# Graph attention and routed experts: strips of rows 64p+s, and constant products in the last steps and in front of the plan

## What was changed

A strip s is no longer the rows 128s to 128s+127 but the rows 64p+s, with p the partition. So one partition's rows of eight strips lie side by side in x (8 KB), and those of four strips side by side in the table (4160 B), while the rows of adj of one strip lie 64 rows (2 MB) apart. The numbers of the rows (`token_no`) follow. The constant products in front of `fold` and `tail_scores` now stand in every step up to 63, those at the end of a step in every step up to 62, and 30 more stand between `totals` and `plan_rows`.

```diff
+        x_strips = x.rearrange("(p s) d -> p s d", p=P)
+        adj_strips = adj.rearrange("(p s) c -> p s c", p=P)
+        table_strips = table[0:N, :].rearrange("(p s) d -> p s d", p=P)
...
-                sp.dma_start(x_sb[:, bass.ds(g * GROUP, GROUP), :],
-                             x[bass.ds(g * GROUP * P, GROUP * P), :].rearrange("(r p) d -> p r d", p=P)
+                sp.dma_start(x_sb[:, bass.ds(g * GROUP, GROUP), :], x_strips[:, bass.ds(g * GROUP, GROUP), :]
                              ).then_inc(xg_in[par], 16)
...
-                sp.dma_start(raw_all[:, b * 2 * C:(b + 1) * 2 * C], adj[bass.ds(t * P, P), h * 2 * C:(h + 1) * 2 * C]).then_inc(raw_in[b], 16)
+                sp.dma_start(raw_all[:, b * 2 * C:(b + 1) * 2 * C], adj_strips[:, bass.ds(t, 1), h * 2 * C:(h + 1) * 2 * C].rearrange("p o c -> p (o c)")).then_inc(raw_in[b], 16)
...
-            pool.iota(token_no[:, :], [[P, NS]], base=0, channel_multiplier=1,
+            pool.iota(token_no[:, :], [[1, NS]], base=0, channel_multiplier=NS,
...
-                pool.dma_start(table[bass.ds((g * GROUP + r) * P, CHUNK * P), :].rearrange("(r p) d -> p r d", p=P),
+                pool.dma_start(table_strips[:, bass.ds(g * GROUP + r, CHUNK), :],
                                table_rows_sb[par][:, r:r + CHUNK, :]).then_inc(tab_out[par], 16)
...
             def step(u, par, do):
-                if do.ahead:
+                if do.attend:
                     keep_busy(u, par, 2)
                 if do.search:
                     fold(u + LAG, par, 0)
-                if do.ahead:
+                if do.attend:
                     keep_busy(u, par, 4)
...
-                if do.ahead:
+                if do.fetch:
                     keep_busy(u + 1, 1 - par, 9)
...
             totals(0)
+            keep_busy(NS, 0, 30)
             plan_rows(0)
```

More of the change, by code:

```diff
@@ L111, in gat_moe @@
         w1_sb = x_flat[:, E * D:E * D + E * (DH * H + 1)].rearrange("p (e n) -> p e n", e=E)
+        x_strips = x.rearrange("(p s) d -> p s d", p=P)
+        adj_strips = adj.rearrange("(p s) c -> p s c", p=P)
+        adj_columns = adj.rearrange("(p s) (c b) -> p s c b", p=P, b=NS)
+        table_strips = table[0:N, :].rearrange("(p s) d -> p s d", p=P)
         W_STRIP = (E * D + E * (DH * H + 1)) // D
@@ L478, in dense @@
                         sp.nop(nofuse=True)
-                        sp.dma_start(adj_block[:, :], adj[bass.ds(t * P, P), bass.ds(b * P, P)]).then_inc(d_in, 16)
+                        with nc.allow_non_contiguous_dma(reason="the general path takes every NS-th column"):
+                            sp.dma_start(adj_block[:, :], adj_columns[:, bass.ds(t, 1), :, bass.ds(b, 1)].rearrange("p o c i -> p (o c i)")
+                                         ).then_inc(d_in, 16)
                         sp.wait_ge(d_in, (t * NS + b) * 16 + 16)
@@ L485, in dense @@
                         sp.nop(nofuse=True)
-                        sp.dma_start(G[0][:, 0, :], table[bass.ds(b * P, P), :]).then_inc(d_wh, 16)
+                        sp.dma_start(G[0][:, 0, :], table_strips[:, bass.ds(b, 1), :].rearrange("p o d -> p (o d)")).then_inc(d_wh, 16)
                         sp.wait_ge(d_wh, (t * NS + b) * 16 + 16)
@@ L490, in dense @@
                     sp.nop(nofuse=True)
-                    sp.dma_start(xr[par], x[bass.ds(t * P, P), :]).then_inc(xr_in[par], 16)
+                    sp.dma_start(xr[par], x_strips[:, bass.ds(t, 1), :].rearrange("p o d -> p (o d)")).then_inc(xr_in[par], 16)
                 dense_strips(sp, dense)
```

## The program it belongs to

```python
# x (8192, 256) f32; adj (8192, 8192) int32, about 4 ones in a row; 32 experts, H = 64
def gnn(h, adj, W, a):
    Wh = h @ W
    e = leaky_relu((Wh @ a1)[:, None] + (Wh @ a2)[None, :], 0.2)
    e = where(adj > 0, e, -9e15)
    return elu(softmax(e, axis=1) @ Wh)

def ffn(xf):                                   # one expert per row
    idx = argmax(xf @ router_w.T + router_b, axis=-1)
    h = relu(einsum('nd,ndh->nh', xf, W1[idx]) + b1[idx])
    return relu(einsum('nh,nhd->nd', h, W2[idx]) + b2[idx])

x = x + gnn(layernorm(x), adj, W, a)
x = x + ffn(layernorm(x))
```

## Where the time went without the edit

| what | value |
|---|---|
| median of 3 runs | 1069.76 us (1067.42 to 1073.47) |
| the profiled execution: its time, its span | 1064.78 us, 1063.0 us |
| PE, DVE, ACT, POOL busy | 892.9, 759.0, 787.1, 682.8 us |
| mean granted TensorE clock | 0.91 |
| granted clock, slices 33 to 36 of 40 (about 850 to 957 us) | 0.7, 0.6, 0.5, 0.9 |
| bytes moved, mean rate | 357.32 MB, 336 GB/s |
| packets; under 2 KB | 84778; 52655 |
| load of a group of x, issue to landing | 17.0 us (8 loads of 1024 KB) |
| write of table rows, issue to landing | 9.2 us (16 writes of 520 KB) |

### Profiler output for the unedited kernel

One profiled execution on the slowest core, in us unless ns is written; L12 is line 12 of the kernel. 1 busy time (PEld: TensorE's weight loads), 2 busy tenths in 40 slices (PEclk: granted clock), 3 DMA queues, 4 the chain that ended last, 5 costly groups with the idle time before them and its releaser, 6 DMA issues.

```text
span 1063.0 us, 25562 instructions
## 1 busy us (share of the span) xinstructions
PE 892.9 (84%) x4523; PEld 613.1 (58%) x4524; DVE 759.0 (71%) x4010; ACT 787.1 (74%) x1339; POOL 682.8 (64%) x766
## 2 busy tenths in 40 slices
PE   5999488889898989989898999889888867288994
PEld 4777255556565656556565566655555556266773
DVE  5878267778787877778797787877788775445663
ACT  2656678889799888888798988988898811166663
POOL 3777356666667666675676766766677675156664
PEclk9999679898899899998898988989999976599998
DMA  9998979999999999999999999999999996155551
GB/s 351 392 383 280 367 252 413 370 403 376 383 410 415 391 415 403 404 402 388 387 412 390 415 395 399 408 387 388 408 407 406 323 225 146 35 160 164 176 169 48
DMA packets 84778, 357.32 MB, mean 336 GB/s; under 512 B 26070, under 2 KB 52655, under 8 KB 68353
## 3 DMA queue, kind: packets, MB, share of 16 engines
q1 hardware_dynamic: 56226, 296.78, 73.0%
q0 software_dynamic: 27776, 60.06, 15.9%
q10 hardware_dynamic: 736, 0.05, 0.0%
HBM read 343.67 MB, written 32.05 MB: 353 GB/s over the span
## 4 chain that ended last, share of the span: by engine, by line
PE 31%; DMA 28%; issue 18%; POOL 13%; DVE 8%; POOLq 1%; DVEq 0%; ACT 0%; ACTq 0%
DMA G_all<-wh_table,idx 24%; POOL G_all L614 11%; PE psO L1661 8%; PE psW L1577 6%; PE psO L1586 3%; PE psO L1798 3%; PE psF L1595 2%; DMA out_x<-raw_all,tok 2%; POOL out_x L690 1%; PE psO L1663 1%; PE psT L1671 1%; DMA wh_table<-mean_sb 1%; PE psL L1787 1%; PE psO L1568 1%; PE psW L1787 1%
## 5 line engine op out<-in xcount | busy, mean ns | idle before, releaser
L614 POOL DMA_INDIRECT G_all<-wh_table,idx x384 | 410.5, 1069 | 229.9 <-issue 125.1
L737 ACT ACTIVATE sg<-raw_all,minus_tiny 128x1024 fp8e4<-128x1024 int32 x256 | 311.7, 1218 | 3.6 <-DMA raw_all<-in_adj 3.3
L740 ACT ACTIVATE sg<-raw_all,minus_half 128x1024 fp8e4<-128x1024 int32 x256 | 313.6, 1225 | 0.0
L1586 PE MATMUL psO<-word_no,share 128*128 128x512 bf16 x885 | 212.0, 381 | 0.0
L1661 PE MATMUL psO<-G_all,diag 128*128 128x256 f32 x640 | 194.3, 462 | 15.0 <-DVE diag L1161 14.7
L1661 PEld LDWEIGHTS psO<-G_all,diag 128*128 128x128 f32 x640 | 143.1, 233 | 42.0 <-issue 17.9
L1586 PEld LDWEIGHTS psO<-word_no,share 128*128 128x128 bf16 x885 | 87.9, 104 | 91.2 <-issue 1.5
L1595 PE MATMUL psF<-sg,fold_w 128*128 128x512 bf16 x512 | 134.3, 385 | 0.0
L900 DVE MAX8 top_word<-psF 128x8 f32<-128x256 f32 x256 | 107.9, 424 | 12.8 <-issue 10.5
L690 POOL DMA_INDIRECT out_x<-raw_all,tok x81 | 79.0, 975 | 58.3 <-DVE raw_all L1517 29.7
L644 POOL DMA_INDIRECT regions<-x,posu x64 | 67.8, 1059 | 41.5 <-issue 23.7
(11 more groups left out here) (224 smaller groups left out, 1856.6 us busy)
## 6 DMA issues: line engine op xcount, KB each, us to landing
raw_all<-in_adj SPq DMA_DIRECT2D x128, 2048.0 KB
raw_all<-regions SPq DMA_DIRECT2D x84, 130.0 KB
wh_table<-G_all POOLq DMA_DIRECT2D x16, 520.0 KB, 9.2
x_sb<-in_x SPq DMA_DIRECT2D x8, 1024.0 KB, 17.0
G_all<-wh_table,idx POOLq DMA_INDIRECT x384
regions<-pad_row SPq DMA_DIRECT2D x32, 130.0 KB
x_sb<-in_L_ffn_W SPq DMA_DIRECT2D x4, 512.0 KB
x_sb<-in_L_ffn_W SPq DMA_DIRECT2D x8, 256.0 KB
```

The source lines that it names most:

```text
L614: pool.indirect_dma_start(out=G[par][:, k, :], out_offset=None, in_=table[:, :], in_offset=bass.IndirectOffsetOnAxis(ap=idx[par][:, k:k + ...
L737: act.activation(sign_of[par][q][0], raw_of[b][q % 2][0], ACT.Identity, bias=minus_tiny[:, 0:1], scale=TINY, saturate=False)
L740: act.activation(sign_of[par][q][1], raw_of[b][q % 2][1], ACT.Sign, bias=minus_half[:, 0:1], saturate=False).then_inc(a_sg, 1)
L1586: pe.matmul(psO[par][:, :], share[:, :], word_no[:, 0:2, :].rearrange("p q w -> p (q w)"), start=True, stop=True)
```

## On the chip

The edit cost 3.7% of the run time.

The changed kernel took 1111.27 us (median of 10 runs, 1103.24 to 1118.40) against 1070.66 us of the kernel before in the same ten rounds: a ratio of 1.0372, with a 95% interval of 1.0330 to 1.0413. It is slower by about 40 us.

A forecast was written before the change was run, and what follows sets the result against it. The prediction took the kernel to be bound by its transfers from about 150 us on. From 1069.8 us it took off 2 and 5 us and added 1 us: 1063.8, say 1064 us, with a range of 1050 to 1081 us.

The forecast's parts named there:

- The loads of adj: Long stretch of steps from about 150 us: rows 2 MB apart load at the same 400 GB/s, so no change.
- the strongest way to the other side: Rows 2 MB apart meet in memory, adj loads slow by 3%: 21 us more, 1085 us; chance of any slowdown over 0.5%: 0.22.
- The pieces of x and of the table: First stage: pieces eight and four times as large shorten only its start and the landing of the last rows, 2 us gained.
- The products in the last steps: Drain: warm weighted sums take 2.40 instead of 4.46 us; five steps could return 2 us each, half remains, 5 us gained.
- The 30 products in front of the plan: Before the plan: 8 to 9 us of products overrun PE's wait by 3 us, warmer first blocks return 2 us; cost 1 us.

## Looking back

### Why the prediction was wrong

The prediction expected 1064 us against 1069.8 us before, in a range of 1050 to 1081; the kernel took 1111.27 us against 1070.66 us.

**The loads of adj: the step that failed.** It said that rows 2 MB apart instead of 32 KB would load at the same rate. With only these loads changed the kernel took 1110.5 us, 1.0417 times the kernel before (1.0311 to 1.0524); with all of the change but these loads it took 1075.75 us, 1.0108 times (1.0047 to 1.0170). Spacing the 128 rows of a load exactly 2 MB apart is the main cause of the 40 us. The rate between 200 and 800 us fell from 399 to 377 GB/s, and a step of the kernel grew from 12.22 to 12.83 us: 32.6 us over 53.5 steps. With rows 63 apart instead of 64 the time was 1065.80 us (ratio 0.9975, 0.9928 to 1.0021), with rows 8 apart, 256 KB, 1069.98 us (ratio 1.0004, 0.9964 to 1.0044; that kernel read the same 1010 rows about eight times over). So it is neither the distance as such nor, as far as this run tells, any power of two, but the spacing of 2 MB.

The Trainium skill, page "DMA: Bandwidth & Descriptors", section "Latency and other measured facts", has this effect for copies of 16 KiB pieces between tensors in memory: 164 GB/s at a row pitch of 2 MiB, 103 GB/s at 4 MiB, and the full 214 GB/s when that 4 MiB pitch is padded by 4 KiB. The direction agrees with these runs, and so does the cure by a slightly other pitch, here 32 KB less; the size does not carry over, since here only 5 to 6% of the rate were lost. Its explanation, that streams in step meet on the same channels of the memory, is called an inference there, and no run here shows it either. What the traces show is that the median packet stayed at 615 to 616 ns and that the slow tail grew (90th percentile 656 to 795 ns).

The prediction named this as the strongest way to the other side, with 3% of 700 us and 1085 us. That this spacing slows the loads was right; the size was 5% of the steps, the chance was put too low, and the range, which ended at 1081 us, left out even the 1085 us of this rival. What the profile of before said of it: a DMA share of 1.00 in 600 us leaves no slack, so any doubt about the addresses of those bytes weighs more than all the other terms together. A gain of 6 us was set against it.

**The pieces of x and of the table, put at 2 us gained.** They gained nothing. With only these larger pieces the kernel took 1071.92 us, a ratio of 1.0029 (0.9992 to 1.0065). That PE, and not the transfers, led in this stage was right. What was overlooked is the very start: the first products wait for two vectors of 1 KB, and these landed after 12.7 us instead of 5.5 us; the end of the first stage came 7.1 us later. The two vectors move in 512 packets of 4 B, and where the other queue had 16 KB packets under way, each queue began 60 packets in 2 us: a small packet waited for a large one each time. By the Trainium skill, "DMA: Bandwidth & Descriptors", section "Queues, rings and completion order", each engine takes turns between its queues a whole packet at a time. The trace agrees, with these 60 and 60 packets.

**The products in the last steps, put at 5 us gained.** They gained about nothing. With only the products added, the part from the last load of adj to the moment when the number of block steps is ready took 101.3 instead of 101.9 us. Of the two last sums on the chain one became warm and saved its 2 us (2.40 instead of 4.46 us), the other stayed at 3.96 us (3.95 before); and 15 products, 3.24 us, lay on the chain between the two, which then started 10.35 instead of 9.02 us apart. The prediction halved its gain for this; it should have taken all of it.

**The 30 products in front of the plan, put at 3 us lost and 2 us given back.** With only the products added they lasted 9.15 us, close to the estimate of 8 to 9 us, and made the gap from the number of block steps to its first read 5.0 instead of 1.3 us: 3.7 us lost. In the changed kernel they lasted 7.90 us and the gap was 3.4 us. Nothing came back in the blocks, 141.3 us against 140.5: behind the read the granted clock was 0.63 instead of 0.50, but PE had only 2.6 us of work in the first 7.4 us. Both sets of products together cost 0.5% (ratio 1.0050, 1.0015 to 1.0086).

The parts add up roughly: about 5 us for the products and 3 us for the pieces are close to the 11.5 us (5 to 18) that both cost together, and the loads of adj make up the remaining 29 us of the 40. Alone on the kernel before, these loads cost 44 us (33 to 56, from two runs); why they would cost more alone than in the whole change, or whether that is only the spread between runs, was not settled.

### What to carry to other kernels

When a layout is changed to make small transfers longer, look first at what it does to the addresses of the large ones: 128 rows exactly 2 MB apart cost 4% of this kernel, and 63 rows apart or 256 KB apart cost nothing that could be told. In a stretch with a DMA share of 1.00, a change that leaves the bytes alone can still change the time through their addresses, and that doubt deserves the first place in the sum. A change that makes the pieces of large loads longer also makes a small load on another queue wait longer, as its small packets take turns with the large ones. Products that keep TensorE's clock up pay only where PE waits longer than they last; count each one against the wait that it fills.

### What was unexpected of the hardware

The loss does not show in the usual packet: the median of the 16 KB packets stayed at 615 to 616 ns at every spacing, and only the tail moved, the 90th percentile from 652 to 656 ns (rows 63 and 1 apart) and 669 ns (rows 8 apart) to 795 ns (rows 64 apart). Larger pieces of one load delayed another, tiny one: 5.3 to 9.8 us became 11.6 to 13.0 us for two loads of 1 KB, each cut into packets of 4 B, since each small packet waited for one of the large ones.
